# A fused patch-embedding, attention and feed-forward block: the feed-forward step with four expert heads summed on GpSimd, gates for two heads at a time, and the norm and negations off VectorE

## The chip, the cores and the metric

The kernel runs on one core of a Trainium2 chip. The metric is the device time of one execution in microseconds (us). Five engines work at once: TensorE (PE in the views; its weight loads are PEld), VectorE (DVE), ScalarE (ACT), GpSimd (POOL), and SyncE (SP), which only issues DMAs here. They are ordered by semaphores alone: each instruction may wait for a semaphore to reach a value and may raise one when it is done.

## What is computed

The reference, cut to what matters. The change lies in the last part, the feed-forward.

```python
h = tok(x)                       # layernorm of patches, matmul, layernorm: 8 x 64 tokens of 256
h = concatenate([h, txt], axis=1)                     # 8 x 192 tokens
h = h + attn(layernorm(h))       # 16 heads of 64, two null keys, alibi, causal
h = h + ffn(layernorm(h))

def ffn(x, W_up, W_down, W_q, keys, down_embed, up_embed):      # x is 1536 tokens x 256
    q = x @ W_q.T                                     # 2 halves x 4 heads x 64
    sim = q . keys                                    # 2 x 4 heads x 64 keys per token
    sx, ix, sy, iy = top 8 of each half
    all_scores = sx[:, None] + sy[None, :]            # 64 pairs of keys per head
    scores, pk = top_k(all_scores, 8)                 # the 8 experts (of 1024) of a head
    w = silu((x . down_embed[expert]) * softmax(scores))
    experts_states = sum over heads and experts of w * up_embed[expert]
    dense = silu(x @ W_up.T) @ W_down.T
    return dense + experts_states
```

## The kernel before

The 1536 tokens are 12 tiles of 128. Attention runs first, over 32 pairs of heads; the feed-forward of the first two tiles is started inside the last four pairs (`tile` 0 to 3 in `pair`). Then comes the feed-forward proper, written on every engine as the same software pipeline (`steps`): `step(t, slot, a, b, c, d)` works on four tiles at once. Part `a` is the attention output, residual and norm of tile t+2; `b` the choice of experts of tile t+1; `c` the expert weights of tile t; `d` the down and up products of tile t-1. Each engine executes its own list in the order in which the code writes it, so a wait at one instruction holds all those behind it on that engine. Step 0 has no `d`, steps 1 to 9 have all four, step 10 has no `a`, step 11 is `drain`.

The experts are never gathered. TensorE computes the product of a token with all 1024 down embeddings (`expert_dots`, into PSUM banks 2 and 3). GpSimd builds the unnormalised probability of every expert as an outer product of exponentials (`probabilities`, `pxy`, one instruction of 1024 columns per head). VectorE multiplies the two (`gates`), ScalarE takes silu (`silu`, into `gsil`), VectorE masks what is not chosen (`weights`, into `wh[:, h]`), with the mask from a small matmul (`count_less_rank`, which gives `f_dif`). The four heads share the up embeddings, so their weights are summed and transposed: GpSimd adds heads 1 to 0 and 3 to 2 (`add_pair`, `f_sum`), and TensorE transposes heads 0 and 2 of each of the 8 chunks of experts into the same PSUM, which adds them (`weights_T`, 16 matmuls by the identity). ScalarE copies that to `wT` (`w_copies`, `f_wT`), and `up` multiplies by `up_embed`.

The choice of experts is VectorE's: the largest 8 of each half (`best_scores`: `top`, `cand`, `best`), their places (`positions`: `tix`, and `cand2`, the candidates without the best), which pairs were chosen (`chosen`), how many per row (`count`), and ranks (`dif`, `nr`). ScalarE computes the exponentials with the negated maxima `ntop` and `nbest` as bias (`exponentials`) and converts the indices (`indices`, `f_tix`). The norm ahead of the feed-forward is bn_stats and bn_aggr on VectorE, a power on GpSimd (`frs`), and `fn` = (hid - mean) * frs on VectorE, which TensorE then transposes (`f_T`).

What TensorE does in a full step, in order:

```python
out_projection(t + 2); count_less_rank(t, 0); weights_T(t - 1); expert_dots(t + 1)
count_less_rank(t, 1); down(t - 1); count_less_rank(t, 2); up(t - 1); f_T(t + 2)
count_less_rank(t, 3); key_scores(t + 2); dense_up(t + 1); transposes of nr
```

## Time and profile before

| | us |
|---|---|
| median of 3 runs (631.97 to 632.45) | 632.4 |
| the profiled execution | 633.0 |
| its span, first to last instruction | 631.2 |
| PE busy in the span | 586.9 |
| DVE busy | 532.2 |
| ACT busy | 445.8 |
| POOL busy | 382.1 |

The time of an execution is its span and what lies around it, 1.8 us here. Busy times are of each engine alone and overlap. A busy engine is not yet one that sets the end: that is read from waits and from the chain that ended last. The TensorE clock that was granted is 0.978 of full speed over the whole span.

### The profile page before, as it was taken

Reading aid. Unit: us, or ns where it says so; the run is one execution under the profiler, and the core shown is the slowest. Engines: PE = TensorE matmul, PEld = TensorE weight load, DVE = VectorE, ACT = ScalarE, POOL = GpSimd, SP = SyncE. Lnnn points to the kernel's source line nnn. Section 1 sums busy time; section 2 is a strip of 40 time slices with the busy share of each in tenths; the row PEclk is TensorE's granted clock in tenths of the full one; section 3 lists DMA queues with packets and bytes.
Section 4 is the critical chain, followed back from the end, with each engine's and each line's share of the span. In section 5 each row is a group of like instructions: output and inputs, shape, how many; then the busy total and the mean of one; then the engine's idle time right before and its main releaser. Section 6 shows DMA issues by size and latency. Waiting matters only on the chain.

```text
span 631.2 us, 14453 instructions
## 1 busy us (share of the span) xinstructions
PE 586.9 (93%) x4369; PEld 483.1 (77%) x4369; DVE 532.2 (84%) x1809; ACT 445.8 (71%) x1355; POOL 382.1 (61%) x454
## 2 busy tenths in 40 slices
PE   1958899999999999999998599999999999999897
PEld 1848799988888898888875277787777777777686
DVE  4483799989998899999877989999999999999881
ACT  1477798879888888888765755855765764774850
POOL 7285577666666776666624466566567467468450
PEclk9969999999999999999998889999999999999899
DMA  8940000000000000000002100100110111000000
GB/s 245 336 172 1 1 2 3 2 3 3 1 2 2 3 1 2 2 2 4 1 2 65 36 17 18 35 29 5 33 33 0 33 52 39 0 8 10 0 9 18
DMA packets 19295, 19.37 MB, mean 31 GB/s; under 512 B 2194, under 2 KB 17698, under 8 KB 18980
## 3 DMA queue, kind: packets, MB, share of 16 engines
q1 hardware_dynamic: 19236, 18.64, 8.8%
q8 instruction: 30, 0.49, 0.3%
q14 instruction: 29, 0.24, 0.1%
HBM read 12.87 MB, written 1.57 MB: 23 GB/s over the span
## 4 chain that ended last, share of the span: by engine, by line
PE 79%; DVE 11%; issue 3%; ACT 2%; POOL 2%; DMA 1%; SPq 0%; DVEq 0%; ACTq 0%; POOLq 0%
PE psum L1071 13%; PE psum L1161 6%; PE psum L1142 6%; PE psum L1277 6%; PE psum L1271 6%; PE psum L1092 6%; PE psum L1081 5%; PE psum L1251 5%; PE psum L1115 5%; PE psum L1102 5%; PE psum L1265 4%; PE psum L1155 3%; PE psum L1258 3%; PE psum L1126 3%; PE psum L1034 1%
## 5 line engine op out<-in xcount | busy, mean ns | idle before, releaser
L419 POOL TENSOR_TENSOR pxy<-epx 128x1024 f32<-128x1024 f32 x48 | 90.3, 1902 | 74.4 <-ACT epx L852 74.4
L366 POOL TENSOR_TENSOR pbias<-dist,slope 96x292 f32<-96x292 f32 x64 | 70.8, 1107 | 23.4 <-POOL kT L356 10.4
L351 POOL TENSOR_TENSOR rn<-rn,half 128x12 f32<-128x12 f32 x32 | 73.4, 2295 | 2.7
L729 DVE SCALAR_TENSOR_TENSOR wh<-psum,gsil 128x1024 f32<-128x1024 f32 x48 | 58.5, 1221 | 9.9 <-PE psum L1258 8.6
L1071 PE MATMUL psum<-Wq_sb,xnT_all 128*128 128x128 f32 x384 | 62.0, 284 | 1.8 <-ACT kT L827 1.8
L819 ACT ACTIVATE up_sb<-up_sb,rowmin 96x98 f32<-96x98 f32 (+1 forms) x128 | 51.7, 406 | 14.6 <-DVE rowmin L562 14.6
L819 ACT ACTIVATE S<-S,rowmin 96x98 f32<-96x98 f32 (+1 forms) x128 | 51.7, 407 | 10.8 <-DVE rowmin L562 10.7
L1071 PE MATMUL psum<-Wkv_sb,aT_all 128*128 128x128 f32 x384 | 58.9, 276 | 0.0
L713 DVE SCALAR_TENSOR_TENSOR pxy<-psum,rz,pxy 128x1024 f32<-128x1024 f32 x48 | 58.2, 1274 | 0.0
L428 POOL TENSOR_TENSOR wh<-wh 128x1024 f32<-128x1024 f32 x22 | 52.0, 2365 | 6.8 <-DVE wh L738 6.8
L1071 PEld LDWEIGHTS psum<-Wq_sb,xnT_all 128*128 128x128 f32 x384 | 50.9, 193 | 5.7 <-ACT qT L825 2.2
L1071 PEld LDWEIGHTS psum<-Wkv_sb,aT_all 128*128 128x128 f32 x384 | 51.0, 193 | 0.0
L1251 PEld LDWEIGHTS psum<-fT,Wup_sb 128*128 128x128 f32 x384 | 44.8, 192 | 6.1 <-issue 5.1
L1081 PE MATMUL psum<-Wkv_sb,aTv 128*128 128x128 f32 x384 | 49.0, 277 | 0.0
L975 ACT ACTIVATE gsil<-pxy 128x1024 f32<-128x1024 f32 x48 | 47.5, 1054 | 1.2 <-DVE pxy L713 0.4
L1161 PE MATMUL psum<-down_sb,fT 128*128 128x512 f32 x96 | 45.8, 622 | 0.5 <-DVE pxy L713 0.5
L1251 PE MATMUL psum<-fT,Wup_sb 128*128 128x128 f32 x384 | 44.9, 275 | 0.6 <-ACT oT L892 0.6
L1081 PEld LDWEIGHTS psum<-Wkv_sb,aTv 128*128 128x128 f32 x384 | 45.4, 192 | 0.0
L349 POOL TENSOR_SCALAR rn<-ss 128x12 f32<-128x12 f32 x32 | 7.9, 247 | 61.9 <-DVE ss L547 61.9
L1277 PE MATMUL psum<-up_sb,wT 128*128 128x256 f32 x192 | 43.8, 380 | 1.2 <-ACT wT L989 1.2
L1092 PE MATMUL psum<-kT,qT 64*96 64x98 f32 (+1 forms) x512 | 43.2, 302 | 1.1 <-ACT kT L827 1.1
L1271 PE MATMUL psum<-Wdn_sb,act 128*128 128x256 f32 x192 | 43.6, 379 | 0.0
(154 smaller groups left out, 1536.9 us busy)
## 6 DMA issues: line engine op xcount, KB each, us to landing
oTs<-oT SPq DMA_DIRECT2D x8, 512.0 KB, 3.5
Wkv_sb<-Wkv SPq DMA_DIRECT2D x1, 2048.0 KB, 9.4
oT<-patches SPq DMA_DIRECT2D x4, 384.0 KB, 7.1
out<-hid SPq DMA_DIRECT2D x12, 128.0 KB, 1.7
Wq_sb<-Wq SPq DMA_DIRECT2D x1, 1024.0 KB, 4.9
Wout_sb<-Wout SPq DMA_DIRECT2D x1, 1024.0 KB, 11.6
Wup_sb<-WupT SPq DMA_DIRECT2D x1, 1024.0 KB, 13.5
down_sb<-downT SPq DMA_DIRECT2D x1, 1024.0 KB, 11.1
```

The source lines that it names most:

```text
L351: nc.gpsimd.tensor_tensor(rn[:], rn[:], half[:, 0:4 * TPG], ALU.pow).then_inc(a_rn, 1)
L366: nc.gpsimd.tensor_tensor(pbias[:, hh, :], dist[:], slope[:, bass.ds(m * 2 + hh, 1)].broadcast_to([QB, SC]), ALU.mult).then_inc(a_bias, 1)
L419: nc.gpsimd.tensor_tensor(pxy[:, h], e[:, h * EX:(h + 1) * EX].unsqueeze(2).broadcast_to([P, EX, NKEY]), e[:, RH * EX + h * NKEY:RH * EX + ...
L729: nc.vector.scalar_tensor_tensor(out=wh[:, h, :], in0=psum[:, at * 512:at * 512 + EXPERTS], scalar=0.0, in1=gsil[:, h].rearrange("p x y -> ...
L819: nc.scalar.activation(S[s][:, b, hh, lo:lo + cnt], S[s][:, b, hh, lo:lo + cnt], ACT.Exp, bias=rowmin[:, b, hh, q:q + 1], scale=-1.0, accu ...
L1071: last = mm(bank[t // 2][:, ((t % 2) * 2 + j) * P:((t % 2) * 2 + j + 1) * P], lhs[:, c, g * TOK + t * P:g * TOK + (t + 1) * P], w[:, c, m ...
L1081: last = mm(bank[2][:, t * P:(t + 1) * P], aTv[:, c, t * P:(t + 1) * P], Wkv_sb[:, c, m * P + INNER:(m + 1) * P + INNER], start=(c == 0), ...
L1092: last = mm(bank[3 + 2 * b + hh][0:QB, at:at + cnt], qT[lo:lo + DH, s, b * N + q * QB:b * N + (q + 1) * QB], kT[lo:lo + DH, s, b, 0:cnt], ...
L1161: last = mm(bank[2 + k][:], fT[:, slot, c, :], down_sb[:, c, k * 512:(k + 1) * 512], start=(c == 0), stop=(c == DC - 1))
L1251: last = mm(bank[4 + k][:, j * P:(j + 1) * P], Wup_sb[:, c, f * P:(f + 1) * P], fT[:, slot, c, :], start=(c == 0), stop=(c == DC - 1))
L1271: mm(bank[home][:, 0:DIM], act[:, slot, k, :], Wdn_sb[:, k, :], start=(k == 0), stop=False)
L1277: last = mm(bank[home][:, 0:DIM], wT[:, e, :], up_sb[:, e, :], start=False, stop=(e == EC - 1))
```

## The change

In the feed-forward:
- `weights_T` transposes one head instead of two in steps 1 to 10. GpSimd adds all four heads: `add_heads` three times a step (0 into 1, 2 into 3, 1 into 3) instead of `add_pair` twice. The last two tiles keep one addition and three transposed heads.
- `gates` treats two heads in one instruction of 2048 columns, without the softmax factor `rz`; ScalarE applies `rz` as the scale of `silu`.
- The norm `fn` moves from VectorE to ScalarE, as two activations: the bias `fnb` = -mean * frs and then `fn`. The negations `ntop` and `nbest`, the mask `over` and a negated mean `fnm` are on GpSimd.
- VectorE's list is reordered: the places come ahead of `best`, the residual and the statistics stand between other work, `softmax_sum` comes late.
- On TensorE `expert_dots` goes ahead of `weights_T`; on ScalarE `exponentials` and `indices` go ahead of `w_copies`.

```diff
             def ffn_norm(t):
                 wait_alone(pool, f_stats, 2 * t + 2, "pool")
+                if not isinstance(t, int) or t > 0:
+                    wait_alone(pool, f_norm, t, "pool")
                 nc.gpsimd.tensor_scalar(frs[:], fmv[:, 1:2], EPS, None, ALU.add).then_inc(f_rstd, 1)
-                pool.wait_ge(f_rstd, 2 * t + 1)
+                nc.gpsimd.tensor_scalar(fnm[:], fmv[:, 0:1], -1.0, None, ALU.mult).then_inc(f_rstd, 1)
+                pool.wait_ge(f_rstd, 3 * t + 2)
                 nc.gpsimd.tensor_tensor(frs[:], frs[:], half[:, 0:1], ALU.pow).then_inc(f_rstd, 1)
+
+            def negatives(t):
+                wait_alone(pool, f_sel, t * SEL_LEN + SEL_TOP, "pool")
+                nc.gpsimd.tensor_scalar(ntop[:], top[:, :, :, 0:1].rearrange("p a h k -> p a (h k)"), -1.0, None,
+                                        ALU.mult).then_inc(f_arg, 1)
...
-            def add_pair(t, k):
-                pool.wait_ge(f_wh, 4 * t + 2 * k + 2)
-                if k == 0:
+            def add_heads(t, into, other):
+                if into == 1:
+                    pool.wait_ge(f_wh, 4 * t + 2)
                     pool.wait_ge(f_last, t + 1)
-                nc.gpsimd.tensor_tensor(wh[:, 2 * k, :], wh[:, 2 * k, :], wh[:, 2 * k + 1, :], ALU.add).then_inc(f_sum, 1)
+                elif other == 2:
+                    pool.wait_ge(f_wh, 4 * t + 4)
+                else:
+                    pool.wait_ge(f_sum, 3 * t + 2)
+                nc.gpsimd.tensor_tensor(wh[:, into, :], wh[:, into, :], wh[:, other, :], ALU.add).then_inc(f_sum, 1)
 
             def counts(t):
+                wait_alone(pool, f_tix, 2 * t + 1, "pool")
+                nc.gpsimd.tensor_scalar(over[:], tixf[:], float(EX), None, ALU.is_ge).then_inc(f_over, 1)
                 pool.wait_ge(f_ohx, 3 * t + 1)
-                pool.wait_ge(f_cnt, 2 * t + 2)
+                pool.wait_ge(f_cnt, t + 1)
                 nc.gpsimd.tensor_tensor(ohx[:], ohx[:], count[:].unsqueeze(2).broadcast_to([P, RH, EX, TOPK]),
                                         ALU.mult).then_inc(f_ohx, 1)
+                pool.wait_ge(f_over, t + 1)
+                if not isinstance(t, int) or t > 0:
+                    pool.wait_ge(f_last, t)
...
+                if b and c:
+                    negatives(t + 1)
                 if b:
                     probabilities(t + 1, 0)
                     probabilities(t + 1, 1)
...
                 if c:
-                    add_pair(t, 0)
+                    add_heads(t, 1, 0)
                 if b:
                     probabilities(t + 1, 2)
                     probabilities(t + 1, 3)
                 if c and not (isinstance(t, int) and t >= TILES - 2):
-                    add_pair(t, 1)
+                    add_heads(t, 3, 2)
+                    add_heads(t, 3, 1)
...
-                    positions(0, 0)
+                    without_best(0)
                 probs_copy(k, 0)
                 if tile == 2:
-                    best_scores(0, 0)
+                    key_tops(0, 0)
+                    candidates(0)
+                    key_indices(0, 0)
+                    best_pairs(0)
                     divide(k + 1, 0, 1 - s)
...
-            def gates(t, h):
-                dve.wait_ge(f_px, 4 * t + h + 1)
-                x = pxy[:, h].rearrange("p x y -> p (x y)")
-                nc.vector.scalar_tensor_tensor(
-                    out=x, in0=psum[:, 2 * 512:4 * 512], scalar=rz[:, h:h + 1], in1=x, op0=ALU.mult,
-                    op1=ALU.mult).then_inc(f_gate, 1)
+            def gates(t, k):
+                dve.wait_ge(f_px, 4 * t + 2 * k + 2)
+                x = pxy[:, 2 * k:2 * k + 2].rearrange("p h x y -> p h (x y)")
+                nc.vector.tensor_tensor(x, psum[:, 2 * 512:4 * 512].unsqueeze(1).broadcast_to([P, 2, EXPERTS]), x,
+                                        ALU.mult).then_inc(f_gate, 1)
...
                     last_dots(t)
-                    for h in range(RH):
-                        gates(t, h)
+                    for k in range(2):
+                        gates(t, k)
                 if b:
-                    best_scores(t + 1, other)
+                    key_tops(t + 1, other)
                 if c:
                     weights(t, 0)
                 if b:
-                    positions(t + 1, other)
+                    candidates(t + 1)
+                    key_indices(t + 1, other)
+                    best_pairs(t + 1)
+                if a:
+                    ffn_hid(t + 2)
+                if b:
+                    without_best(t + 1)
+                if a:
+                    ffn_stats(t + 2)
                 if c:
                     weights(t, 1)
                 if a:
-                    ffn_hid(t + 2)
+                    ffn_mean(t + 2)
                 if b:
-                    softmax_sum(t + 1)
+                    chosen_pairs(t + 1)
+                    chosen_rows(t + 1)
+                    pair_counts(t + 1)
                 if c:
                     last_expert(t)
                 if b:
-                    chosen_pairs(t + 1)
-                if a:
-                    ffn_norm(t + 2)
-                if b:
-                    pair_counts(t + 1)
+                    key_distances(t + 1)
                 if c:
                     weights(t, 2)
                 if d:
                     finish(t - 1)
+                if b:
+                    softmax_sum(t + 1)
                 if c:
                     weights(t, 3)
                 if b:
...
+            def ffn_norm(t):
+                ac.wait_ge(f_rstd, 3 * t + 3)
+                nc.scalar.activation(fnb[:], fnm[:], ACT.Copy, scale=frs[:]).then_inc(f_mean, 1)
+                ac.wait_ge(f_mean, t + 1)
+                nc.scalar.activation(fn[:], hid[:, bass.ds(t, 1), :].rearrange("p a d -> p (a d)"), ACT.Identity,
+                                     bias=fnb[:], scale=frs[:]).then_inc(f_norm, 1)
...
             def silu(t, h):
-                ac.wait_ge(f_gate, 4 * t + h + 1)
-                nc.scalar.activation(gsil[:, h].rearrange("p x y -> p (x y)"),
-                                     pxy[:, h].rearrange("p x y -> p (x y)"), ACT.Silu).then_inc(f_sil, 1)
+                ac.wait_ge(f_gate, 2 * t + h // 2 + 1)
+                nc.scalar.activation(gsil[:, h].rearrange("p x y -> p (x y)"), pxy[:, h].rearrange("p x y -> p (x y)"),
+                                     ACT.Silu, scale=rz[:, h:h + 1]).then_inc(f_sil, 1)
...
-                if d:
-                    w_copies(t - 1)
                 if b and c:
                     exponentials(t + 1, other)
                     indices(t + 1)
+                if d:
+                    w_copies(t - 1)
                 if a:
+                    ffn_norm(t + 2)
                     fT_copy(t + 2, slot)
                     sim_copy(t + 2, slot)
...
-            def weights_T(t, heads=(0, 2)):
+            def weights_T(t, heads=(3,)):
...
+                if b and c:
+                    pe.wait_ge(f_gate, 2 * t + 2)
+                    expert_dots(t + 1, other)
                 if d:
                     pe.wait_ge(f_act, 2 * t + 2)
-                    pe.wait_ge(f_sum, 2 * t)
+                    pe.wait_ge(f_sum, 3 * t)
                     weights_T(t - 1)
-                if b and c:
-                    pe.wait_ge(f_gate, 4 * t + 4)
-                    expert_dots(t + 1, other)
                 if c:
                     pe.wait_ge(f_wh, 4 * t + 1)
                     count_less_rank(t, 1)
```

TensorE in step 10 (steps 1 to 9 have the same rows here). The row of `fT` is `expert_dots`, that of `ident,wh` is `weights_T`, those of `spread,nrT` are `count_less_rank`; `Wdn_sb` is `down`, `up_sb` is `up`. Before:

```order
L1258 MATMUL psum<-spread,nrT 128x512 x2
L1265 MATMUL psum<-ident,wh 128x128 x16
L1161 MATMUL psum<-down_sb,fT 128x512 x4
L1258 MATMUL psum<-spread,nrT 128x512 x2
L1271 MATMUL psum<-Wdn_sb,act 128x256 x8
L1258 MATMUL psum<-spread,nrT 128x512 x2
L1277 MATMUL psum<-up_sb,wT 128x256 x8
```

And in the changed kernel:

```order
L1318 MATMUL psum<-spread,nrT 128x512 x2
L1221 MATMUL psum<-down_sb,fT 128x512 x4
L1325 MATMUL psum<-ident,wh 128x128 x8
L1318 MATMUL psum<-spread,nrT 128x512 x2
L1331 MATMUL psum<-Wdn_sb,act 128x256 x8
L1318 MATMUL psum<-spread,nrT 128x512 x2
L1337 MATMUL psum<-up_sb,wT 128x256 x8
```

Eight of the sixteen transposes are gone, and the rest stand behind `expert_dots`.

ScalarE in the same step, from the last silu of `wsil` on; `epx` is `exponentials`, `tixf` and `tiy` are `indices`, `wT` is `w_copies`. Before:

```order
L983 ACTIVATE wsil<-epx,dl 128x64 x4
L989 COPY wT<-psum 128x512 x2
L850 ACT_TABLE_LOAD
L850 ACTIVATE epx<-sim,ntop 128x16
...
L860 ACTIVATE epx,zs<-best,nbest 128x8
L865 CAST tixf<-tix 128x32
L866 ACTIVATE tiy<-tix 128x32
```

And in the changed kernel:

```order
L1042 ACTIVATE wsil<-epx,dl 128x64 x4
L907 ACT_TABLE_LOAD
L907 ACTIVATE epx<-sim,ntop 128x16
...
L917 ACTIVATE epx,zs<-best,nbest 128x8
L922 CAST tixf<-tix 128x32
L923 ACTIVATE tiy<-tix 128x32
L1048 COPY wT<-psum 128x512 x2
```

The copies of `wT`, which `up` waits for, have moved behind the whole of the exponentials.

VectorE in the third of the last four attention pairs (`tile` 2), where `pTs` and `up_sb<-psum` are copies of attention probabilities that TensorE waits for, and `rrec` and the TENSOR_SCALARs are their division. Before:

```order
L570 COPY pTs<-psum 98x576
L604 MAX top<-sim 128x8 x8
L606 TENSOR_TENSOR cand<-top 128x256
L609 TENSOR_SCALAR ntop<-top 128x8
L613 MAX best<-cand 128x8 x4
L615 TENSOR_SCALAR nbest<-best 128x4
L575 RECIPROCAL rrec<-rowsum 96x4
...
L570 COPY up_sb<-psum 98x576
L621 MAX_INDEX tix<-top,sim 128x8 x8
```

And in the changed kernel:

```order
L597 COPY pTs<-psum 98x576
L632 MAX top<-sim 128x8 x8
L636 TENSOR_TENSOR cand<-top 128x256
L643 MAX_INDEX tix<-top,sim 128x8 x8
L648 MAX best<-cand 128x8 x4
L602 RECIPROCAL rrec<-rowsum 96x4
...
L597 COPY up_sb<-psum 98x576
```

The eight MAX_INDEX of the first tile now stand ahead of the copy, where the negations have left.

## Rows read from the trace of the kernel before

**Rows 1.** Busy time of each engine (instructions) in a stretch of one step

```profile
core 0: us, PE busy (x) PEld busy (x) DVE busy (x) ACT busy (x) POOL busy (x), PEclk, DMA share, GB/s
411.20:434.60 23.40, 23.40 (x124) 17.86 (x124) 21.87 (x64) 15.20 (x39) 14.79 (x10) 1.00 0.07 23
```

**Rows 2.** Timeline of DVE, `last_dots`, one each step: start, duration

```profile
346.65 0.15 DVE L721 TENSOR_TENSOR dl<-psum,rz 128x4 f32<-128x4 f32 x1
369.92 0.15 DVE L721 TENSOR_TENSOR dl<-psum,rz 128x4 f32<-128x4 f32 x1
394.55 0.15 DVE L721 TENSOR_TENSOR dl<-psum,rz 128x4 f32<-128x4 f32 x1
...
581.38 0.15 DVE L721 TENSOR_TENSOR dl<-psum,rz 128x4 f32<-128x4 f32 x1
605.39 0.15 DVE L721 TENSOR_TENSOR dl<-psum,rz 128x4 f32<-128x4 f32 x1
```

**Rows 3.** Chain that ended last, inside step 5: start, length

```profile
470.25 1.75 PE psum L1265 x16
472.00 3.44 PE psum L1161 x8
...
479.75 3.46 PE psum L1277 x16
```

**Rows 4.** Timeline of DVE, step 5; in brackets its idle time before

```profile
464.71 4.85 DVE L713 SCALAR_TENSOR_TENSOR pxy<-psum,rz,pxy 128x1024 f32<-128x1024 f32 x4
...
484.08 1.23 DVE L729 SCALAR_TENSOR_TENSOR wh<-psum,gsil 128x1024 f32<-128x1024 f32 x1 [0.30 <-PE psum L1258]
```

**Rows 5.** Timeline of ACT, step 5

```profile
467.07 3.90 ACT L975 ACTIVATE gsil<-pxy 128x1024 f32<-128x1024 f32 x4
470.87 1.06 ACT L983 ACTIVATE wsil<-epx,dl 128x64 f32<-128x64 f32 x4
472.03 1.07 ACT L989 COPY wT<-psum 128x512 f32<-128x512 f32 x2
473.12 1.28 ACT L850 ACT_TABLE_LOAD   x1
...
478.38 0.23 ACT L866 ACTIVATE tiy<-tix 128x32 f16<-128x32 uint32 x1
```

**Rows 6.** Groups by line and shape: count, busy us, mean ns, idle before

```profile
L419 POOL TENSOR_TENSOR pxy<-epx 128x1024 f32<-128x1024 f32 x48 | 90.3, 1902 | 74.4 <-ACT epx L852 74.4
L428 POOL TENSOR_TENSOR wh<-wh 128x1024 f32<-128x1024 f32 x22 | 52.0, 2365 | 6.8 <-DVE wh L738 6.8
L553 DVE TENSOR_TENSOR qk<-qk,rn 128x768 f32<-128x768 f32 x32 | 30.4, 949 | 4.8 <-POOL rn L351 4.8
L621 DVE FIND_INDEX8 tix<-top,sim 128x8 uint32<-128x64 f32 x96 | 18.9, 218 | 0.0
...
L594 DVE TENSOR_SCALAR fn<-hid,fmv,frs 128x256 f32<-128x256 f32 x4 | 1.6, 402 | 0.0
```

**Rows 7.** Timeline of POOL and DVE in attention, 308 to 311 us

```profile
308.30 1.66 POOL L366 TENSOR_TENSOR pbias<-dist,slope 96x292 f32<-96x292 f32 x1 [0.28 <-POOL rn L351]
308.48 0.95 DVE L553 TENSOR_TENSOR qk<-qk,rn 128x768 f32<-128x768 f32 x1
...
310.49 0.67 POOL L366 TENSOR_TENSOR pbias<-dist,slope 96x292 f32<-96x292 f32 x1 [0.28 <-POOL kT L356]
```

**Rows 8.** Timeline of all engines, last attention pairs, 326 to 340 us

```profile
326.07 0.44 PE L1148 MATMUL psum<-ident,fn 128*128 128x128 f32 x2
...
326.91 0.45 ACT L892 COPY oT<-psum 128x384 f32<-128x384 f32 x1
...
327.43 0.76 DVE L570 COPY pTs<-psum 98x576 f32<-98x576 f32 x1 [0.80 <-PE psum L1102]
...
332.81 0.75 DVE L570 COPY up_sb<-psum 98x576 f32<-98x576 f32 x1
...
335.02 5.09 PE L1161 MATMUL psum<-down_sb,fT 128*128 128x512 f32 x8
```

**Rows 9.** Timeline of PE in step 10

```profile
586.08 2.66 PE L1265 MATMUL psum<-ident,wh 128*128 128x128 f32 x16 [1.42 <-POOL wh L428]
```

More of the change, by code:

```diff
@@ L637, in chosen_pairs, with pair_counts, key_distances @@
                                         ALU.is_equal).then_inc(f_ohx, 1)
+            def pair_counts(t):
+                after(t, SEL_CHOSEN)
+                nc.vector.tensor_reduce(count[:], chosen[:], axis=AX.X, op=ALU.add).then_inc(f_cnt, 1)
+            def key_distances(t):
                 nc.vector.tensor_tensor(
@@ L640, in chosen_pairs @@
                     tiy[:].unsqueeze(2).broadcast_to([P, RH, NKEY, TOPK]), ALU.subtract).then_inc(f_sel, 1)
-            def pair_counts(t):
-                nc.vector.tensor_scalar(over[:], tixf[:], float(EX), None, ALU.is_ge).then_inc(f_cnt, 1)
-                after(t, SEL_CHOSEN)
-                nc.vector.tensor_reduce(count[:], chosen[:], axis=AX.X, op=ALU.add).then_inc(f_cnt, 1)
             def ranks(t):
```

72 lines of the change are left out of this document (44 added, 28 removed).

## The prediction

> **What bounds the kernel now.** Read the starts of `last_dots` first, since there is one in every feed-forward step [rows 2]. From step 0 to step 1 it is 23.27 us, from 1 to 2 24.63, and from 2 to 10 it is (581.38 - 394.55) / 8 = 23.35 each; the step from 10 to 11 takes 24.01. Steps 2 to 9 therefore decide most of what the change is worth. Then the busy times of one such step: TensorE is busy 23.40 of 23.40 us at full granted clock, VectorE 21.87, ScalarE 15.20, GpSimd 14.79 [rows 1]. Then the chain that ended last: through these steps it stays on TensorE [rows 3]. VectorE's waits say the same from the other side: the last `weights` of a step starts as soon as TensorE has made its mask (0.30 us idle) [rows 4]. So TensorE is the bound there, and VectorE, nearly as full, is not: relief of VectorE alone shows nothing until TensorE gets less to do. Two places are different. In the last attention pairs TensorE waits for VectorE's copies [rows 8], and in step 10 for a sum of GpSimd [rows 9].
>
> I write G for the start of the gates of a step, 464.71 in step 5 [rows 4], and count from it.
>
> **The change, part by part.** All sums are against the profiled execution, 633.0 us. The median of the runs shown is 632.4, so 0.6 comes off at the end.
>
> TensorE, steps 1 to 10. `weights_T` had 16 matmuls in 1.75 us [rows 3], so 8 fewer save 0.87 a step. `expert_dots` (3.44 us [rows 3]) moves ahead of it, which gives GpSimd's sums 3.4 us more. In `drain` three heads were transposed and are still.
>
> ScalarE, steps 1 to 10. Here lies what can take the gain back. `w_copies` used to run from 472.03 [rows 5] and `up` began at 479.75, or G + 15.04 [rows 3], 6.7 us after the copies. Now they come behind `exponentials` and `indices`. Forward from G: the second pair of gates ends at about 4.5 (below), the last two silus at pitch 3.90 / 4 end by 6.4, `wsil` 1.06 gives 7.5, table load to indices (473.12 to 478.61) 5.5 gives 13.0 (12.9, since the copies need not wait for the last to drain), the copies 1.07 give 14.0 [rows 5]. TensorE wants `wT` at 15.04 - 0.87 = 14.17, less a weight load and a semaphore. That is a tie. I take 0.1 us of wait a step, with 0 and 0.5 as bounds: 0 if the gates are a little faster, 0.5 if they are as slow as four old ones. The norm, behind the copies, is hidden: `f_T` comes only after `up`, at about G + 17.6, and `fn` is ready near 16.
>
> The gates. No row has a VectorE TENSOR_TENSOR of 2048 columns. The 768-column one takes 949 ns, a 256-column operation 402 [rows 6]; the line through them gives 2.3 us for 2048, and two of them 4.5 against 4.85 for four [rows 4]. Bounds 4.3 and 5.1 (four of 1.27 without overlap). The first silu must wait for 2.3 instead of 1.3, but in a full step ScalarE is not free until 467.07 = G + 2.36 [rows 5], which covers it. In `drain` nothing covers it: there silu, `wsil` and the copies of `wT` come straight from the gates, and `up` waits for them. The pair ends 1.0 later for the first silu, of which the shorter second pair gives back 0.4: 0.6 us is lost once.
>
> VectorE. `fn` took 0.40 [rows 6], the two negations and `over` less each, gates 0.35: with the gaps after a freshly written operand it loses about 1.5 to 2 us of its step. With TensorE the bound that pays nothing in steps 1 to 9; it gives slack of about 0.9 us ahead of `finish`, which waits for `up`. In step 0 VectorE does set the pace, and there I take 1.1 (bounds 0.7 and 1.6). VectorE's new wait is `chosen_rows` for the indices at G + 13.0, with `last_expert`, `key_distances` and `weights` of head 2 queued behind it; these end near G + 17.0, and TensorE asks for them at about 17.9.
>
> GpSimd. 14.79 busy [rows 1], plus one addition of 2.37 [rows 6] and four small operations, at most 0.3 each: 18.3 of 22.6. But what it loses to VectorE counts too. A `pbias` that began at 308.30, just ahead of VectorE's TENSOR_TENSOR with both inputs in SBUF (308.48, 0.95 us), took 1.66; the same form at 310.49 took 0.67 [rows 7]. VectorE kept its usual 949 ns [rows 6]; GpSimd paid 0.99. Before, VectorE's two-input operations fell where GpSimd was idle; now `chosen`, `ohx` and part of `dif` lie on `probabilities` and `counts`. Their 3072 columns at the rate of [rows 6] are 3.2 us at most, and I take 1.2, as ScalarE's late indices put half of them beside GpSimd's small operations. `f_sum` is then ready at about G + 6, when TensorE wants it at 9.0. Cost nothing; it is exposed if GpSimd's `probabilities` of heads 2 and 3 end later than 2.3 us into the next gates, and I have them about 0.9 us earlier.
> The Trainium skill, SBUF — State Buffer, section Who interferes with whom, has a VectorE instruction with two SBUF inputs contend with a GpSimd instruction that reads SBUF. The row agrees that there is a contention. It adds that whichever comes first keeps the port and the other blocks; in the row GpSimd came first and still paid. By the Trainium skill VectorE would pay in such cases, which is a rival below.
>
> The last attention pairs. `fn` of tile 1 was on VectorE early enough for `f_T` at 326.07. Now ScalarE computes it behind the copy of `oT`, which starts at 326.91 and holds it for 0.36 [rows 8]. Two activations follow, of 1 and 256 columns. Their bounds are the pitches of 64 and 1024 columns, 0.26 and 0.97 [rows 5]; I take 0.25 and 0.55 with a semaphore between, so `f_T` starts at 328.2, 2.1 late, and holds back everything behind it on TensorE, first the transposes for which VectorE's copy at 327.43 waits [rows 8]. From that copy to the one at 332.81 was 5.38 us; eight MAX_INDEX are put between (mean 0.22 us [rows 6], overlapping a little: 1.6) and the negations with their gaps taken out (0.5, an estimate from [rows 6], since they are shorter than `fn`'s 0.40 each). So the second copy, and with it `expert_dots` at 335.02 [rows 8], comes about 2.0 + 1.0 = 3.0 late. Nothing makes that up, since `expert_dots` holds the last transposes. Bounds 1.5 and 5: below if the norm's activations are short, above if the clock falls for longer (next).
>
> Step 10 has no `out_projection`, and TensorE waited 1.42 us for a sum that ended at 586 [rows 9]. With `expert_dots` ahead, that wait is filled. The limit becomes VectorE's list, 22.4 against 24.01 [rows 2]: 1.6 saved (bounds 1.0 and 2.2).
>
> Sum: +3.0 (attention tail) - 1.1 (step 0) - 0.9 (step 1) - 8 x 0.77 (steps 2 to 9) - 1.6 (step 10) + 0.6 (drain) = -6.2. That is 626.8 in the profiled execution and 626.2 as a median.
>
> **The rivals.**
> 1. ScalarE's copies never hold `up`, and the attention tail loses 2.0. Then 8 x 0.87 and one us less: 624.4. For it: the tie above may fall the other way. Against: the MAX_INDEX are a fixed cost.
> 2. The idle TensorE in the tail loses clock for longer. `expert_dots` at 335.02 took 5.09 us against 3.44 at full clock [rows 3, 8], after waiting for VectorE; the clock's lower level is half (1.2 against 2.4 GHz). Wholly at half clock it takes 6.9, 1.8 more, and step 0 may add 1: 629. For it: a second gap of 2 us ahead of the first.
> 3. GpSimd becomes the bound of the step. If it pays all 3.2 us for VectorE's two-input operations instead of 1.2, its 0.9 of slack is gone and 1.1 is added to each step: up to 634, and 631 if it pays 2.6. For it: its cost in [rows 7] is real. Against: half of those operations meet only small work of GpSimd.
> 4. The other side, by one mechanism: VectorE is held by GpSimd. `chosen` at G + 12.2 would wait for a `probabilities` of 1.90 us [rows 6] until 13.3, `last_expert` for GpSimd's product with `count`, `dif` for the next one: together 1.9 us at `weights` of head 2, which then ends at G + 18.9, and TensorE's mask of head 3 waits 1.0. Steps 2 to 9 take 23.5 instead of 23.35, and steps 0 and 10 gain nothing: 633.0 + 3.0 - 0.9 + 8 x 0.15 + 0.6, less 0.6: 636. It decides against the change from about 1.7 us of holding. Against it: VectorE's 32 instances of L553 average 949 ns, though one starts inside a GpSimd instruction [rows 6, 7]. This is what the rule of the port in the Trainium skill would do.
> 5. That the reordering on VectorE does nothing is part of the forecast: outside step 0 and step 10 I give it no gain.
>
> **How the numbers follow.** Chances: forecast 0.48 (alone 624.8 to 628), rival 1 0.20, rival 2 0.13, rival 3 0.13, rival 4 0.06. The range 623.6 to 631.5 leaves out rival 4, the worse half of rival 3, and the far end of rival 1. Anything within 0.2% (631.1 to 633.7) is about what a measurement of this kernel can't tell from no change. Faster: 0.48 + 0.20 + 0.12 + 0.06 = 0.86. Same: 0.05, from rivals 3 and 2. Slower: 0.09.
>
> **What would show it right or wrong.** Eight transposes in 0.87 us and a pitch of `last_dots` of 22.5 to 22.7 in steps 2 to 9. At the first weight load of `up` in these steps the wait is named: for `wT`, short, or none. `f_T` of tile 1 near 328.2 with TensorE waiting for `fn`; `last_dots` of step 0 near 349.6 instead of 346.65. The last `weights` still starts on TensorE's mask. VectorE's durations unchanged where GpSimd runs, GpSimd's longer. I am wrong if `gates` waits for `pxy` (rival 3), if two-input operations of VectorE grow or start late (rival 4), or if step 0 starts less than 1 or more than 5 us later.

## The result and the profile after

| | before | after |
|---|---|---|
| median, lowest to highest (4 runs each) | 632.18 us (631.44 to 632.45) | 627.91 us (627.25 to 628.86) |
| ratio with 95% interval | | 0.9932 (0.9918 to 0.9947) |
| span of the profiled execution | 631.2 us | 626.1 us |
| mean granted clock | | 0.981 |
| busy: TensorE, VectorE, ScalarE, GpSimd | 586.9, 532.2, 445.8, 382.1 us | 576.7, 530.4, 459.5, 432.5 us |

The change makes the kernel 4.3 us faster where 6.2 had been forecast. The time lies inside the range and 1.7 us above the value. What follows compares the two profiled executions piece by piece. `last_dots` again marks the steps; it is L760 now and answers to [rows 2]. Columns: start, duration, engine, line, operation.

```profile
348.11 0.15 DVE L760 TENSOR_TENSOR dl<-psum,rz 128x4 f32<-128x4 f32 x1
370.81 0.15 DVE L760 TENSOR_TENSOR dl<-psum,rz 128x4 f32<-128x4 f32 x1
394.96 0.15 DVE L760 TENSOR_TENSOR dl<-psum,rz 128x4 f32<-128x4 f32 x1
...
576.41 0.15 DVE L760 TENSOR_TENSOR dl<-psum,rz 128x4 f32<-128x4 f32 x1
599.55 0.15 DVE L760 TENSOR_TENSOR dl<-psum,rz 128x4 f32<-128x4 f32 x1
```

| piece | forecast | in the two profiles | worked out |
|---|---|---|---|
| start of the kernel | 0 | -1.6 | ScalarE's copy of V (96x384) that both kernels make ahead of the last attention pair starts at 321.44 before, 319.84 after |
| attention tail | +3.0 | +3.06 | 348.11 - 319.84 = 28.27 against 346.65 - 321.44 = 25.21 |
| step 0 | -1.1 | -0.57 | 22.70 against 23.27 |
| step 1 | -0.9 | -0.48 | 24.15 against 24.63 |
| steps 2 to 9 | -8 x 0.77 | -8 x 0.67 | (576.41 - 394.96) / 8 = 22.68 against 23.35 |
| step 10 | -1.6 | -0.87 | 23.14 against 24.01 |
| drain | +0.6 | +0.74 | 626.1 - 599.55 = 26.55 against 631.2 - 605.39 = 25.81 |
| sum | -6.2 | -5.1, and -3.5 without the start | |

The first line, the start, is luck of that execution. It is there long before the feed-forward: the transposes of the first layer norm already start at 42.04 us in the one and 43.64 in the other. Over the twelve profiles of this study that copy of V starts anywhere from 319.8 to 322.6 us. So one profiled span says little within 2 us, and below I use medians and ratios for whole kernels and differences inside a profile for the pieces.

A full step, from one `gates` to the next, by windows (as [rows 1]):

```profile
core 0: us, PE busy (x) PEld busy (x) DVE busy (x) ACT busy (x) POOL busy (x), PEclk, DMA share, GB/s
440.32:463.01 22.69, 22.66 (x117) 17.02 (x116) 21.67 (x59) 16.35 (x42) 19.52 (x16) 1.00 0.08 23
```

TensorE is still full. GpSimd went from 14.79 to 19.52, but VectorE only from 21.87 to 21.67, though it lost the norm, the negations, `over` and a part of the gates. Where its relief went is seen in step 5 (gates at 463.08), first VectorE, then GpSimd, then ScalarE, then TensorE's weight loads and TensorE itself:

```profile
463.08 4.48 DVE L753 TENSOR_TENSOR pxy<-psum,pxy 128x2048 f32<-128x2048 f32 x2
...
470.21 0.41 DVE L636 TENSOR_TENSOR cand<-top 128x256 f32<-128x256 f32 x1
...
474.05 1.20 DVE L771 SCALAR_TENSOR_TENSOR wh<-psum,gsil 128x1024 f32<-128x1024 f32 x1
...
475.26 1.87 DVE L665 TENSOR_TENSOR chosen<-cand 128x256 f32<-128x256 f32 x1
...
478.38 1.21 DVE L678 TENSOR_TENSOR dif<-ioy,tiy 128x2048 f16<-128x2048 f16 x1
479.52 1.21 DVE L771 SCALAR_TENSOR_TENSOR wh<-psum,gsil 128x1024 f32<-128x1024 f32 x1
481.17 0.42 DVE L788 TENSOR_TENSOR hid<-hid,psum 128x256 f32 x1 [0.43 <-PE psum L1337]
```

```profile
464.89 4.83 POOL L447 TENSOR_TENSOR wh<-wh 128x1024 f32<-128x1024 f32 x2
...
473.08 3.76 POOL L434 TENSOR_TENSOR pxy<-epx 128x1024 f32<-128x1024 f32 x2
...
478.55 1.23 POOL L451 TENSOR_SCALAR over<-tixf 128x32 f32<-128x32 f32 x1
```

```profile
465.56 4.27 ACT L1034 ACTIVATE gsil<-pxy,rz 128x1024 f32<-128x1024 f32 x4
...
476.19 1.05 ACT L1048 COPY wT<-psum 128x512 f32<-128x512 f32 x2
```

```profile
477.29 0.73 PEld L1337 LDWEIGHTS psum<-up_sb,wT 128*128 128x128 f32 x4 [0.42 <-ACT wT L1048]
```

```profile
481.07 0.60 PE L1318 MATMUL psum<-spread,nrT 80*128 80x512 f16 x2
```

Two things are to be seen. `chosen` has two inputs in SBUF and took 1.87 us, where the 128x256 form without company takes 0.42. It starts inside the second product of probabilities, which ends at 473.08 + 3.76 = 476.84, and it ends 0.29 us behind that, at 477.13. The `wh` at 474.05, which reads one of its inputs from PSUM, took its usual 1.20 us inside the same product. And the first weight load of `up` waits 0.42 us for ScalarE's copies of `wT`, here and in each of steps 2 to 9: the tie was lost, though by little.

The attention tail, from that copy of V to the first `last_dots`, went as forecast. TensorE and ScalarE:

```profile
326.75 0.44 PE L1208 MATMUL psum<-ident,fn 128*128 128x128 f32 x2 [2.11 <-ACT fn L892]
...
336.09 5.32 PE L1221 MATMUL psum<-down_sb,fT 128*128 128x512 f32 x8
```

```profile
325.77 0.30 ACT L890 ACTIVATE fnb<-fnm,frs 128x1 f32<-128x1 f32 x1
326.10 0.60 ACT L892 ACTIVATE fn<-hid,fnb,frs 128x256 f32<-128x256 f32 x1
```

### The profile page after: what moved, and what is told of

Its sections match the earlier page's. It is cut to its first block, busy times and chain, and to the rows that moved or that the text cites. A ratio compares the mean times of both kernels' runs of the same rounds, so it can differ in the third digit from the quotient of the medians.

```text
span 626.1 us, 14407 instructions
## 1 busy us (share of the span) xinstructions
PE 576.7 (92%) x4289; PEld 471.7 (75%) x4289; DVE 530.4 (85%) x1737; ACT 459.5 (73%) x1379; POOL 432.5 (69%) x512
## 4 chain that ended last, share of the span: by engine, by line
PE 80%; DVE 10%; ACT 4%; issue 3%; DMA 1%; SPq 0%; POOL 0%; DVEq 0%; ACTq 0%
PE psum L1131 13%; PE psum L1337 7%; PE psum L1202 7%; PE psum L1221 7%; PE psum L1331 6%; PE psum L1152 6%; PE psum L1311 6%; PE psum L1141 5%; PE psum L1175 5%; PE psum L1162 5%; PE psum L1215 4%; PE psum L1318 3%; PE psum L1186 3%; PE psum L1325 2%; DMA oT<-patches 1%
## 5 line engine op out<-in xcount | busy, mean ns | idle before, releaser
L447 POOL TENSOR_TENSOR wh<-wh 128x1024 f32<-128x1024 f32 x32 | 75.8, 2369 | 8.8 <-DVE wh L780 8.1
L753 DVE TENSOR_TENSOR pxy<-psum,pxy 128x2048 f32<-128x2048 f32 x24 | 53.9, 2280 | 0.2 <-POOL pxy L434 0.2
L1034 ACT ACTIVATE gsil<-pxy,rz 128x1024 f32<-128x1024 f32 x48 | 51.5, 1143 | 2.7 <-DVE pxy L753 2.7
L1337 PEld LDWEIGHTS psum<-up_sb,wT 128*128 128x128 f32 x192 | 35.6, 190 | 11.1 <-ACT wT L1048 6.5
```

Of the source, the lines that this page charges most:

```text
L447: nc.gpsimd.tensor_tensor(wh[:, into, :], wh[:, into, :], wh[:, other, :], ALU.add).then_inc(f_sum, 1)
L1337: last = mm(bank[home][:, 0:DIM], wT[:, e, :], up_sb[:, e, :], start=False, stop=(e == EC - 1))
```

## Experiments

Ten more kernels ran. Ratios are to the kernel before, run on the same chip in the same session, and where two kernels are compared as wholes the ratios count more than the medians; pitch and tail are of the one profiled execution of each kernel. "pitch" is the mean of steps 2 to 9 from `last_dots`; "tail" is from that copy of V to the first `last_dots`.

| kernel | median us | ratio (95%) | pitch | tail |
|---|---|---|---|---|
| before, in four sessions | 631.3 to 632.4 | 1 | 23.35 | 25.21 |
| changed | 627.91 | 0.9932 (0.9918 to 0.9947) | 22.68 | 28.27 |
| a, two heads summed on TensorE | 635.54 | 1.0062 (1.0036 to 1.0087) | 23.36 | 27.29 |
| b, four gates | 626.46 | 0.9915 (0.9892 to 0.9938) | 22.49 | 26.97 |
| c, norm ahead of the exponentials | 628.61 | 0.9937 (0.9916 to 0.9958) | 22.68 | 26.46 |
| d, indices of tile 0 later | 627.03 | 0.9911 (0.9881 to 0.9941) | 22.68 | 25.98 |
| e, VectorE's old order | 630.55 | 0.9977 (0.9960 to 0.9993) | 23.19 | 25.87 |
| f, b and c and d | 623.21 | 0.9853 (0.9832 to 0.9874) | 22.49 | 25.17 |
| g, copies between | 630.33 | 0.9965 (0.9949 to 0.9980) | 22.74 | 28.27 |
| h, three additions alone | 634.05 | 1.0033 (1.0018 to 1.0047) | 23.81 | 23.52 |
| i, h with the sums later | 625.85 | 0.9931 (0.9905 to 0.9958) | 22.71 | 23.53 |
| j, e with the sums later | 627.07 | 0.9940 (0.9921 to 0.9959) | 22.68 | 25.98 |

### a: two heads on TensorE again

```
-                    add_heads(t, 3, 1)
-            def weights_T(t, heads=(3,)):
+            def weights_T(t, heads=(1, 3)):
```

> The changed kernel, but with TensorE adding heads 1 and 3 by transposing again (as before the change) and GpSimd doing only two of its three additions per step; everything else of the change stays and nothing is left out. Theory (TensorE's chain sets a full step's pitch and what shortened it is the eight matmuls taken away): TensorE does some 0.9 us more per step, the 0.2 us that the second pieces of up wait for the copies of the weights go, and the pitch of steps 2 to 9 returns from 22.68 to 23.35 to 23.55 us; with the slower start of the feed-forward in the attention tail (+3.0) the whole kernel takes 632 to 635 us, as long as before the change or longer. Rival (VectorE's order and lighter load shortened the full steps, TensorE's share only follows): the pitch stays below 23.0 and the kernel at 627 to 629 us.

The pitch is 23.36 and the kernel is slower than before, 0.5 us above what had been expected. So the rest of the change, with 0.6 us less on VectorE (21.24 busy in a full step against 21.87), is worth nothing in full steps as long as TensorE has its sixteen matmuls, and the eight taken away are worth all of the 0.67. The theory holds.

### b: four gates with the reciprocal

```
-    nc.vector.tensor_tensor(x, psum[...].unsqueeze(1).broadcast_to([P, 2, EXPERTS]), x, ALU.mult)
+    nc.vector.scalar_tensor_tensor(out=x, in0=psum[...], scalar=rz[:, h:h + 1], in1=x, op0=ALU.mult, op1=ALU.mult)
-    ... ACT.Silu, scale=rz[:, h:h + 1])
+    ... ACT.Silu)
```

These are the two operations, cut down; `gates` is called four times a step again, once for each head.

> The changed kernel, but with VectorE's gates back to four instructions, one per head, each multiplying by the reciprocal of the softmax sum as well, and ScalarE's silus without the scale operand; nothing is left out. Theory (ScalarE's copies of the transposed weights are the second end of the tie in full steps, 0.2 us late, because the silus start after a pair of gates instead of after one and take 1143 ns in place of 1054): the first silu starts about 1 us earlier after the start of the step, the copies end 0.3 us or more earlier, the wait of up for them goes, and the pitch of steps 2 to 9 becomes about 22.5 us; the drain loses 0.6 to 0.8 us. In sum 2 to 2.5 us faster than the changed kernel, 625 to 626 us. Rival (VectorE is close to the bound, and its gates cost 0.4 us more per step): no change or up to 3 us slower, 628 to 631 us, with longer waits of w2 and w3's readers.

Timeline of ScalarE, then of TensorE's weight loads, in step 5 of b (gates at 462.94):

```profile
465.43 3.90 ACT L1035 ACTIVATE gsil<-pxy 128x1024 f32<-128x1024 f32 x4
...
475.68 1.05 ACT L1049 COPY wT<-psum 128x512 f32<-128x512 f32 x2
```

```profile
476.85 1.27 PEld L1338 LDWEIGHTS psum<-up_sb,wT 128*128 128x128 f32 x6
```

The copies end at 476.73, 13.79 us behind the gates, where they end 14.16 behind them in the changed kernel; the weight load waits for nothing, and the pitch is 22.49, which is 23.36 less the 0.87 of eight matmuls. The 0.37 us is that of the silus: 3.90 us for four without the scale operand, 4.27 with it. It is the operand and not the gates beside them: all 48 silus of the changed kernel took 1.13 to 1.16 us each and all 48 of b 1.05 to 1.06, the last of a step too, which starts when the gates have ended. The first silu did not start earlier, since in a full step ScalarE is busy until then; that part of the expectation was wrong. Pairing the gates gains nothing here: VectorE saves 0.37 us that it can spare, and ScalarE pays 0.37 that it can't. As a whole kernel b is not told apart from the changed one (the intervals of the ratios overlap); its gain is read from the pieces.

### c and d: the attention tail

```
+                if tile in (0, 1):
+                    ffn_norm(tile)
                 if c2:
                     exps(k + 2, 0, s)
...
-                if tile in (0, 1):
-                    ffn_norm(tile)
```

> The changed kernel, but in the attention tail ScalarE applies the feed-forward norm of tiles 0 and 1 ahead of the exponentials of its last pairs, not behind its last copy of o; nothing is left out. Theory (the +3.0 us at the start of the feed-forward come from TensorE's transposes of fn waiting 2.1 us for ScalarE, which stands behind its exponentials and copies): the first transposes of fn(1) wait for less, and the first last-dots start 1.5 to 2 us earlier; the kernel takes 626 us. Rival (what follows, VectorE's copies and the key search, was late by itself): the dots start at the same time, 627.9 us; or, if fn is not ready when ScalarE comes to it, the exponentials wait and the tail is 1 to 2 us longer, 629 to 630 us.

In d, `key_indices(0, 0)` moves from tile 2 to `if tile == 3:`, ahead of `without_best(0)`.

> The changed kernel, but VectorE finds the key indices of tile 0 in the last tile group of the attention (as before the change) and not in the one ahead of it; nothing is left out. Theory (in the tail 1.5 us of VectorE's work stands ahead of the copies for which TensorE waits): TensorE's pieces up(0) start about 1 us earlier and the kernel takes 626.5 to 627.5 us. Rival (VectorE has slack there; what is moved then delays softmax, chosen pairs and counts of tile 0, which step 0's weights wait for): the same or up to 1.5 us slower, 628 to 629.5 us.

In c the transposes of `fn` no longer wait, and the tail is 26.46 against 28.27: 1.8 us. In d it is 25.98 against 27.29 and 26.97 in a and b, which have the changed kernel's tail: 1.0 to 1.3 us. I compare d with a and b because the granted clock fell at another place in the tail in these three: ahead of the dots, which then took 3.62 us, where in the changed kernel and c it fell on the dots (5.32 and 4.93). In a it fell for longer than in b and d, so the 1.0 against b is the better of the two figures. Here is a, ahead of the dots and in them; the third number from the end is the granted clock:

```profile
328.00:332.50 4.50, 4.50 (x26) 4.49 (x25) 3.10 (x20) 1.98 (x9) 0.48 (x1) 0.50 0.02 5
337.60:341.30 3.70, 3.70 (x14) 1.73 (x12) 0.76 (x1) 3.70 (x20) 3.08 (x2) 1.00 0.00 0
```

With both edits, f has 25.17 against 25.21 before (dots 5.07 and 5.09, the clock low at the same place). So the +3.06 is these two moves, within the 0.3 us by which a and b differ in theirs. In the medians of c and d alone a gain of one or two us does not stand out from the start of the kernel, which varies as much: d took the time expected, c 2.6 us more.

### e: VectorE's steps in the old order

```
                     key_tops(t + 1, other)
+                    candidates(t + 1)
+                    best_pairs(t + 1)
                 if c:
                     weights(t, 0)
                 if b:
-                    candidates(t + 1)
                     key_indices(t + 1, other)
-                    best_pairs(t + 1)
...
```

The lines left out put the residual and the statistics of the norm in one piece, `softmax_sum` ahead of `last_expert` and the counts last, and in the attention the indices of tile 0 where d has them.

> The changed kernel, but with VectorE's steps of the feed-forward in the order of before the change (sums and best pairs ahead of the first weights, indices behind them, norm statistics in one piece, softmax sum ahead of the last expert, counts last), and with them the place of tile 0's indices in the attention; its instructions are those of the changed kernel and nothing is left out. Theory (in full steps TensorE and the copies of the transposed weights set the pitch, VectorE has some 0.7 us to spare): the pitch of steps 2 to 9 stays at 22.68 us within 0.05, steps 0 and 10, where VectorE is the late one, take 0.3 to 0.7 us more each, and the kernel takes 627.5 to 629 us. Rival (the order is what gave the full steps their 0.67 us): the pitch is 23.0 to 23.4 and the kernel takes 631 to 634 us. On the long instances of the comparison that gives the chosen pairs (1.87 us in place of 0.42): if it is held by GpSimd's product of probabilities, it takes 0.42 us wherever it starts behind the end of that product, and is stretched to just past that end wherever it starts inside it.

The theory fell: the pitch is 23.19 (23.24 to 23.26 in most steps), so without the new order the change would have gained a quarter of what it did in full steps. Steps 0 and 10, which were to be longer by 0.3 to 0.7 us each, are 22.83 and 23.13, longer by 0.13 and not at all. `chosen` took 0.42, as expected for a start behind GpSimd's product. But another operation with two inputs in SBUF was long instead. Groups by line in eight steps from 390 us on, `cand` of before, changed, and e:

```profile
L606 DVE TENSOR_TENSOR cand<-top 128x256 f32<-128x256 f32 x8 | 3.4, 425 | 1.2
```

```profile
L636 DVE TENSOR_TENSOR cand<-top 128x256 f32<-128x256 f32 x8 | 3.3, 418 | 0.0
```

```profile
L636 DVE TENSOR_TENSOR cand<-top 128x256 f32<-128x256 f32 x8 | 11.9, 1489 | 1.6 <-DVE top L632 0.8
L665 DVE TENSOR_TENSOR chosen<-cand 128x256 f32<-128x256 f32 x7 | 2.9, 419 | 0.0
```

That gave a new theory: GpSimd now makes two additions in a row behind the gates, and in the old order `cand` falls into the second.

### g: the copies of wT between the exponentials

```
                 ac.wait_ge(f_arg, 2 * t + 1)
                 ...
+                if d:
+                    w_copies(t - 2)
                 ac.wait_ge(f_arg, 2 * t + 2)
```

> The changed kernel, but with ScalarE's two copies of the transposed weights between its exponentials of the keys and those of the pairs, not behind the indices; nothing is left out. Theory (the second pieces of up wait in full steps for these copies alone, 0.2 us): the copies end about 2 us earlier, the wait goes and the pitch is 22.49 us, as with four gates; 626 us. Rival (the later exponentials delay GpSimd's products, and with them the counts, the second addition or the next step's gates): the pitch stays at 22.6 to 22.8 or grows to 23, 628 to 631 us.

The wait of `up` is gone, but the rival came true: in steps 3 to 8 TensorE's last mask now waits 0.23 us for VectorE's weights. The indices are cast 0.9 us later, VectorE's `ohx` waits 0.38 us for them, and these steps take 22.60. Step 9 and step 10 take 23.65 and 23.78. Timeline of GpSimd and of VectorE of g, in step 5 and in step 9, and TensorE's last mask in step 9:

```profile
480.33 2.03 POOL L454 TENSOR_TENSOR ohx<-ohx,count 128x512 f32<-128x512 f32 x1
```

```profile
480.00 1.22 DVE L678 TENSOR_TENSOR dif<-ioy,tiy 128x2048 f16<-128x2048 f16 x1
```

```profile
570.21 1.36 POOL L454 TENSOR_TENSOR ohx<-ohx,count 128x512 f32<-128x512 f32 x1 [0.24 <-DVE count L675]
```

```profile
570.37 2.28 DVE L678 TENSOR_TENSOR dif<-ioy,tiy 128x2048 f16<-128x2048 f16 x1
```

```profile
573.85 0.60 PE L1320 MATMUL psum<-spread,nrT 80*128 80x512 f16 x2 [1.29 <-DVE wh L771]
```

In step 5 `dif` comes first and GpSimd's product takes 2.03 in place of 1.27. In step 9 the product comes first and `dif` takes 2.28 in place of 1.22. Half a microsecond in the order of two starts decides which engine pays, and when VectorE pays the mask waits 1.06 us more and so does the step. By the ratios g is 2.1 us slower than the changed kernel, of which steps 2 to 10 of this profile show 1.1; where the rest lies in its other executions is not shown.

### h and i: the three additions alone, and one move

h is the kernel before with the additions, TensorE's new order and ScalarE's copies behind the indices. i has one edit more: `best_scores` of the kernel before is split, the eight maxima (`key_tops`) stay, and the rest, the sums `cand`, the best pairs and the negations, moves behind the weights of head 0.

```
-                    best_scores(t + 1, other)
+                    key_tops(t + 1, other)
                 if c:
                     weights(t, 0)
+                if b:
+                    best_scores(t + 1)
```

> The kernel before the change with one part of it: GpSimd makes three additions and TensorE transposes one head, with TensorE's dots ahead of these transposes and ScalarE's copies behind its exponentials and indices, as the changed kernel has them; gates, norm, negations and VectorE's order are those of before, and nothing is left out. Theory (with eight matmuls less, VectorE's own chain becomes the bound, since in the kernel before it waited in a step of 23.36 us only 0.5 us for others): the pitch of steps 2 to 9 is 22.8 to 22.9 us, and what the rest of the change is for in full steps is to get from there below TensorE's 22.49; the attention's tail keeps its time; 627 to 628 us. Rival 1 (VectorE's lightening gives nothing): the pitch is 22.49 to 22.68 us and the kernel at 624 to 626 us, faster than the changed one. Rival 2 (the third addition makes GpSimd late): the pitch is 23.2 us or more and the kernel at 631 us or more.

> The kernel with the three additions alone (gates, norm, negations and VectorE's order of before), with one move: the sums of pairs (two SBUF inputs), the best pairs and the two negations stand behind the weights of head 0 and not ahead of them; nothing is left out. Theory (in the three-additions kernel the sums, 1.17 us on average in place of 0.42, are held by GpSimd's second addition, which ends 7.0 us after the gates begin, and VectorE's chain passes this on to every step): behind the weights they start at 6.9 us or later, take 0.42 to 0.5 us, and the pitch of steps 2 to 9 falls from 23.81 by the 0.75 us of holding to 23.0 to 23.2; the kernel takes 627 to 629 us. Rival (the sums are long for another reason, or what is won there is lost again in ScalarE's later exponentials): they stay above 1 us, or the pitch stays at 23.6 or more and the kernel at 632 to 634 us.

Timelines of h, VectorE, GpSimd and TensorE's last mask (gates at 462.07), and the same of i (gates at 460.27):

```profile
468.09 1.21 DVE L611 TENSOR_TENSOR cand<-top 128x256 f32<-128x256 f32 x1
```

```profile
464.19 4.83 POOL L432 TENSOR_TENSOR wh<-wh 128x1024 f32<-128x1024 f32 x2
```

```profile
481.24 0.61 PE L1266 MATMUL psum<-spread,nrT 80*128 80x512 f16 x2 [1.11 <-DVE wh L737]
```

```profile
467.18 0.41 DVE L613 TENSOR_TENSOR cand<-top 128x256 f32<-128x256 f32 x1
```

```profile
462.38 4.82 POOL L432 TENSOR_TENSOR wh<-wh 128x1024 f32<-128x1024 f32 x2
```

```profile
478.26 0.60 PE L1271 MATMUL psum<-spread,nrT 80*128 80x512 f16 x2 [0.31 <-DVE wh L740]
```

In h the additions end at 469.02 and `cand` at 469.30, 0.28 behind. VectorE hardly waits otherwise, TensorE's mask waits 1.11 us for it in each step, and the pitch is 23.81: with GpSimd's third addition and no more, the kernel is slower than before. I had expected 22.8 to 22.9, so h missed by a microsecond a step. In i `cand` starts 6.91 us behind the gates, the additions end at 6.93, and it takes 0.41; the pitch falls by 1.1 us to 22.71, more than the 0.75 of holding by itself and below the 23.0 to 23.2 expected, and the kernel by 6.4 us (1.0033 to 0.9931 of before; 8.2 by the medians, which are of two sessions). What the move gives beside the 0.75 is not isolated. With this one move the eight matmuls give in full steps what they give in the changed kernel, without VectorE's relief and without the loss in the tail. As a whole kernel i is not told apart from the changed one (0.9931 against 0.9932), though its profile has the shorter tail.

### j: e with the sums later

The edit puts `candidates` and `best_pairs` behind `weights(t, 0)` in e.

> The kernel with all of the change but VectorE's old order in the feed-forward steps, with one move: the sums of pairs and the best pairs stand behind the weights of head 0, as in the changed kernel; nothing is left out. Theory (of what the new order is worth in full steps, 0.56 us, most is that the sums no longer meet GpSimd's additions, 1.49 against 0.42 us): the sums take 0.42 us, the pitch of steps 2 to 9 falls from 23.24 to 22.5 to 22.7, where TensorE and the copies set it, and the kernel takes 626 to 628 us. Rival (the order is worth what it is because nothing reads what was just written, gaps of 0.15 to 0.3 us at four or five places): the pitch falls by less than half of that and stays above 22.95, 629 to 630 us.

The pitch is 22.68, the changed kernel's to a hundredth. So all that the new order gives in full steps comes with this one place of the sums, behind the additions. That nothing reads what was just written gives nothing there: in j the gaps are back, 0.34 us ahead of the norm's aggregate for one.

### f: the three edits together

> The changed kernel with three edits together: four gates with the reciprocal in them and silus without a scale, the norm of tiles 0 and 1 ahead of ScalarE's last exponentials, and the indices of tile 0 in the last tile group; nothing is left out. Theory (three separate late places): pitch of steps 2 to 9 at 22.49 us (TensorE alone), and the start of the feed-forward 2 to 3 us earlier after the attention's last values than in the changed kernel; 623 to 625 us, a ratio to before of 0.986 to 0.988. Rival (the two edits in the tail are one gain, the second finds nothing to win, and the lower clock of TensorE eats it): 625 to 626.5 us, a ratio of 0.989 to 0.991.

f has the pitch of TensorE alone, 22.49, the tail of before, and a drain of 621.4 - 595.6 = 25.8 us. At 623.21 us and a ratio of 0.9853 it is the fastest version found, some 5 us below the changed kernel. By its profile it is 9.8 us below the kernel before: 0.5 at the start, 0.7 in step 0, 0.8 in step 1, 8 x 0.87, and 0.9 in step 10.

## Why the prediction was right, and where it was wrong

**TensorE bounds the full steps; eight transposes less are the gain.** Right, shown by a: the pitch returns to 23.36. The 0.87 a step is exact (23.36 - 22.49 in b and f).

**The tie at the copies of wT.** The mechanism was right, shown by b. The size was off: 0.1 us forecast, 0.19 measured (22.68 - 22.49), over 8 steps 0.8 us. What was missed is that a silu with a scale operand takes longer, which b shows. The four took 4.27 us in place of the 3.90 that I carried over from before [rows 5].

**The gates at 4.5 us for two.** Measured 4.48. The line through 256 and 768 columns held.

**The attention tail, +3.0.** Measured +3.06, and c, d and f show both of its parts, 1.8 and 1.0 (against b) where 2.0 and 1.0 had been put.

**The drain, +0.6.** Measured +0.74 in the pair of profiles. With four gates it is back at 25.8, so the pair of gates and the longer silus are its cause.

**"That the reordering on VectorE does nothing is part of the forecast" (rival 5).** This step failed. The forecast had VectorE's list short enough in any order, and looked only at whether VectorE is relieved. It never asked what the third addition on GpSimd does to VectorE in the order that was there. e and h measure that: `cand` at 1.49 and 1.17 us, a pitch of 23.19 and 23.81. The forecast came out near only because the new order avoids this, and that is luck: the forecast gave the order nothing in full steps.

**"GpSimd paid 0.99; VectorE kept its usual 949 ns", so rival 4 got 0.06.** This step failed too. From one row [rows 7] I took it that GpSimd pays. In the changed kernel VectorE pays in each full step (`chosen` 1.60 to 1.87 us) and in step 10 (`dif` 2.28 us beside a product of GpSimd that began 0.18 earlier); GpSimd pays when `dif` came first (`over` took 1.23 us for 32 columns, and 0.39 in g, where `dif` came later). The Trainium skill, SBUF — State Buffer, section Who interferes with whom, says whoever comes first keeps the port pair and the other is blocked for the whole instruction, where VectorE has two SBUF inputs and GpSimd reads SBUF. The rows of `chosen`, `cand` and `dif` agree: a held one of 256 columns ends 0.28 to 0.29 us behind GpSimd's instruction. Where the two starts lie within 0.2 us the rows don't agree with each other: `pbias` of [rows 7] began 0.18 us ahead and paid, the products in step 9 of g and in step 10 of the changed kernel began 0.16 and 0.18 ahead and VectorE paid. What decides there stays open. Rival 4 was therefore true in its mechanism and wrong in its price: the hold was put at 1.9 us and is 1.45, and what it costs was put too high. By the forecast's own sum (`weights` of head 2 done at G + 17.0, asked for at 17.9) 1.45 us of holding costs 0.55 a step. In step 5 of the changed kernel these weights are done at 479.52 + 1.21 = 480.73, G + 17.65 with the hold in it, and TensorE's mask, which needs them, starts at 481.07, G + 17.99, without waiting for them; `finish`, next on VectorE, even waited 0.43 us for TensorE. VectorE's list was 0.8 us shorter than forecast, and the hold fell on that slack. In g, where the indices come 0.9 us later, the slack is used up: the mask waits 0.23 us in steps 3 to 8 and 1.29 in step 9, where `dif` is held as well.

**Steps 0, 1 and 10, together -3.6.** Measured -1.9; these sizes were off. In step 0 `chosen` took 2.06 us, the second pair of gates waited 0.17 for GpSimd's product, and VectorE still waited 1.11 for TensorE's last mask. In step 10 TensorE waited 1.27 for the gates, its dots then took 5.40, and `dif` was held for 1.06. In j, where nothing is held in step 0, that step still takes 22.83. So the hold does not explain step 0. Nor does it alone explain step 10: in j `chosen` took 0.42 and `dif` 1.21 there, TensorE's dots 5.40, and the step 23.11; in b and f the dots took 3.70, `dif` 2.28, and the step 23.08 and 23.09. No run has both short. What bounds these two steps, and why step 1 gave 0.48 and not 0.9, stays open. Without the start, the pieces sum to -3.5 where -6.2 was forecast; of that 2.7, these three steps are 1.7, the copies of `wT` 0.8, the drain and the tail 0.2.

**The other rivals.** The pitch of rival 1 exists, but only with other gates. Rival 2 is in the last section. Rival 3 did not occur: VectorE's gates wait for GpSimd's `pxy` in step 0 alone, 0.17 us, and GpSimd's additions end in time for TensorE in every full step. Its times do not follow from its own terms: 1.1 and 0.5 us in each of eight steps give 635.0 and 630.2, where 634 and 631 stand.

## To carry over

Price work moved to GpSimd in both directions: list VectorE's operations with two inputs in SBUF, lay GpSimd's long instructions over them in time, and expect one of the two to be held to the end of the other, whichever starts second, and either where the starts are as near as 0.2 us. Where one of them is on the path, move it by one place before giving its engine less to do; here one move was worth about 6 us (h to i). And where a gain is a tie between two engines, carry each duration over in its new form, with its new operands, and not from the old row.

## What the hardware showed beside that

The end of the attention ran at two clocks. In before and in h TensorE's work up to the dots is the same, and so are its waits (1.71 us for VectorE's copy ahead of the values). Granted clock (third number from the end) while the dots ran, in before and in h:

```profile
335.00:340.00 5.00, 5.00 (x11) 2.17 (x10) 1.55 (x10) 3.96 (x22) 3.76 (x2) 0.70 0.00 0
```

```profile
333.20:336.80 3.60, 3.60 (x13) 1.62 (x11) 1.77 (x12) 3.60 (x20) 2.98 (x2) 1.00 0.00 0
```

The dots took 5.09 us in one and 3.62 in the other, and the tail 25.21 and 23.52. A part of the stretch in before ran at the lower of the two levels, 1.2 in place of 2.4 GHz, after the same idle time. Ten of the twelve profiles have such a stretch in the tail, h and i have none. In before and f it lies on the dots; in the changed kernel and g, which wait 2.11 us for `fn` first, it lies on the dots as well, and in a and b, with the same tail, ahead of them. So rival 2's longer low clock did not occur: the dots took 5.32 us in the changed kernel and 5.09 before. Without the change's two moves in the tail the stretch costs 1.7 us (25.21 less 23.52). It occurs with and without the change, so it is no effect of it. Whether one and the same kernel has it in some executions and not in others is not shown, as each kernel has one profile here; the mean granted clock of the kernel before, 0.978 to 0.984 over its executions, would fit that.
